# A graph convolution's message split moved from VectorE to ScalarE, and VectorE's round put in another order

**Profiler page.** The page is one execution under the profiler, slowest core; times in us unless marked ns, Lnnn a source line. Parts: engine busy times, 40 slices in busy tenths (PEclk is TensorE's granted clock), DMA queues, the critical chain, the costliest instruction groups (busy, mean ns, idle before and its releaser), DMA issues. The chain is left out here.

```text
span 14918.7 us, 359971 instructions
## 1 busy us (share of the span) xinstructions
PE 12468.4 (84%) x110861; PEld 10534.1 (71%) x110861; DVE 10695.1 (72%) x31178; ACT 2889.3 (19%) x4769; POOL 10587.7 (71%) x11087
## 2 busy tenths in 40 slices
PE   3999999959999999699999999997687787877775
PEld 3999999949999999566666666665465566655653
DVE  7999999959999999777777777776655555555555
ACT  0000000000000000133333333333211111111112
POOL 5766666666666666577777777776677777777775
PEclk9999999979999999699999999998767767676676
DMA  3222222232222222255656656565455555555552
GB/s 108 50 49 49 48 48 49 49 68 48 49 49 48 48 49 48 61 169 173 177 173 174 175 173 176 173 175 159 116 146 143 145 142 145 146 142 145 142 145 62
DMA packets 1875633, 1652.83 MB, mean 111 GB/s; under 512 B 1263771, under 2 KB 1493887, under 8 KB 1874063
## 3 DMA queue, kind: packets, MB, share of 16 engines
q10 hardware_dynamic: 820104, 850.52, 17.2%
q1 hardware_dynamic: 699024, 520.30, 12.5%
q0 software_dynamic: 355872, 276.24, 10.9%
HBM read 1034.84 MB, written 622.36 MB: 111 GB/s over the span
## 5 line engine op out<-in xcount | busy, mean ns | idle before, releaser
L985 POOL DMA_INDIRECT s_gt<-ta_d,s_ix x6448 | 6116.7, 949 | 2096.6 <-issue 1944.6
L877 PE MATMUL pair<-g_part,g_Oh 128*128 128x224 bf16 x50778 | 5001.3, 259 | 600.3 <-DVE g_sel L789 413.0
L877 PEld LDWEIGHTS pair<-g_part,g_Oh 128*128 128x128 bf16 x50778 | 4814.4, 98 | 670.5 <-issue 559.9
L772 POOL DMA_INDIRECT g_gt<-ys_d,g_ix x2015 | 1932.9, 959 | 888.5 <-issue 510.1
L772 POOL DMA_INDIRECT g_gt<-xs_d,g_ix x2015 | 1935.1, 960 | 859.3 <-issue 546.1
L689 DVE TENSOR_TENSOR s_P<-psw,dlT 128x1024 f32<-128x1024 f32 x403 | 492.9, 1223 | 1558.1 <-PE psw L1184 1546.2
L818 DVE TENSOR_SCALAR g_Oh<-g_dl,iog 128x384 bf16<-128x384 f16 x5642 | 1484.6, 331 | 52.2 <-DMA g_dl<-hp_d 38.8
L856 ACT ACTIVATE g_sg<-psw 128x384 f32<-128x384 f32 x806 | 395.9, 491 | 5259.6 <-PE psw L889 5259.6
L1162 PE MATMUL pair<-ident,s_gt 128*128 128x128 f32 x3224 | 633.2, 331 | 924.0 <-DMA s_gt<-ta_d,s_ix 923.7
L1184 PEld LDWEIGHTS psw<-s_R,s_P 128*128 128x128 f32 x6448 | 1070.7, 250 | 345.1 <-issue 345.1
L1162 PEld LDWEIGHTS pair<-ident,s_gt 128*128 128x128 f32 x3224 | 449.0, 168 | 1056.0 <-issue 628.7
(11 more groups left out here) (335 smaller groups left out, 14992.4 us busy)
## 6 DMA issues: line engine op xcount, KB each, us to landing
s_dl<-dl_d SPq DMA_DIRECT2D x404, 512.0 KB
seg_d<-s_sg ACTq DMA_DIRECT2D x403, 512.0 KB
seg_d<-g_sg ACTq DMA_DIRECT2D x806, 192.0 KB
s_Bw<-tb_d ACTq DMA_DIRECT2D x3224, 48.0 KB
s_Bw<-tb_d SPq DMA_DIRECT2D x3224, 48.0 KB
s_gt<-ta_d,s_ix POOLq DMA_INDIRECT x6448
e_d<-s_rT ACTq DMA_DIRECT2D x403, 256.0 KB
s_z<-e_d ACTq DMA_DIRECT2D x403, 256.0 KB
```

The costliest lines, as they stand in the source:

```text
L772: eng.indirect_dma_start(out=gt[k][:, s, :], out_offset=None, in_=table[:, :], in_offset=bass.IndirectOffsetOnAxis(ap=ix[k][:, s:s + 1], a ...
L877: last = eng.matmul(near_out(k, t), Oh[k][:, g, 128 * t:128 * t + 128], part[n][:, g, :, :].rearrange("p f l -> p (f l)"), start=g == 0 an ...
L985: eng.indirect_dma_start(out=gt[k][:, s, :], out_offset=None, in_=ta_d[:, :], in_offset=bass.IndirectOffsetOnAxis(ap=ix[k][:, s:s + 1], ax ...
```

**Timings so far.**

- time, median of 3 runs: 14926.93 us (14926.06 to 14927.07)
- profiled execution, first to last instruction (span): 14918.7 us
- what the median has beside that span: 8.2 us
- busy share of the span: PE, PEld, DVE, ACT, POOL: 84%, 71%, 72%, 19%, 71%
- loop g1: first and last copy of sums by ACT begin: 279.6, 3044.9 us
- loop g2: the same: 3281.4, 6063.1 us
- DVE busy, 1400 to 3000 us: 1450.4 of 1600 us
- PE busy, the same stretch: 1479.5 of 1600 us
- POOL busy, the same stretch: 1109.6 of 1600 us
- ACT busy, the same stretch: 113.5 of 1600 us

**Task.**

```python
norm = dis[r] * ew * dis[c]
xw = x @ W.T
msg = xw[r] * norm[:, None]
out = jax.ops.segment_sum(msg, c, num_segments=num_nodes)
return out + b
```

**Modification.** On DVE the two casts of the split and their drains go. ACT makes both casts (`activation(..., ACT.Copy)`), ahead of its copy of sums in each step. DVE's step gets another order: index copy, `chosen`, weights, four of the seven `Oh` instructions, first subtraction, the other three, second subtraction, `P`. Three semaphores tie the two engines: `v_r` (R is made), `v_rest` (rest is made), `a_part` (a cast is made, two per group).

```diff
@@ -697,6 +697,7 @@
         v_p, p_seg, a_seg, a_h, p_pre, p_x, a_sq, v_ln, v_msg = [
             mark(f"e_{n}") for n in ("vp", "pseg", "aseg", "ah", "ppre", "px", "asq", "vln", "vmsg")]
         v_pt, p_rt, v_sum = [mark(f"e_{n}") for n in ("vpt", "prt", "vsum")]
+        v_r, v_rest, a_part = [mark(f"e_{n}") for n in ("vr", "vrest", "apart")]
         p_u, v_red, v_tab = [mark(f"e_{n}") for n in ("pu", "vred", "vtab")]
         p_pe, a_he, p_xe, a_sqe, v_lne, p_zt, a_zt = [
             mark(f"e_{n}") for n in ("ppe", "ahe", "pxe", "asqe", "vlne", "pzt", "azt")]
@@ -795,39 +796,39 @@
                         eng.reduce_sum(gt[k8][:, GA:G, :], own[:, :, :, :], axis=AX.X)
                         eng.drain()
 
-                    def message_parts(eng, k):
-
-                        eng.tensor_copy(Rp[k][:, :, 0, :], R[k][:, :, :])
-                        eng.drain()
-                        eng.tensor_tensor(rest[:, :, :], R[k][:, :, :], Rp[k][:, :, 0, :], ALU.subtract)
-                        eng.drain()
-                        eng.tensor_copy(Rp[k][:, :, 1, :], rest[:, :, :])
-                        eng.drain()
-                        return eng.tensor_tensor(Rp[k][:, :, 2, :], rest[:, :, :], Rp[k][:, :, 1, :], ALU.subtract)
+                    def expanded(h, t, first, end):
+
+                        for g in range(first, end):
+                            last = eng.tensor_scalar(Oh[t % 2][:, g, :], dl[h][:, t % 2 * XP * 128:(t % 2 + 1) * XP * 128],
+                                                     iog[:, g:g + 1], None, ALU.is_equal)
+                        return last
 
                     def step(j, i, b):
+                        k, k8 = (b - L_LN) % 2, (b - L_LN) % 8
+                        t = b - L_PT
+                        h = (t // 2) % 2
                         if stage(j, 0):
                             landed(eng, s_g, GA, i, b, 5)
                             eng.tensor_copy(ix[(b + 3) % 8][:, :], srcT[:, bass.ds((j + 3) * G, G)]).then_inc(v_ix.sem, 1)
-                        if stage(j, L_PT):
-                            t = b - L_PT
-                            h = (t // 2) % 2
-                            eng.wait_ge(s_dl[h].sem, (i * 2 + t // 4 + 1) * 16 + s_dl[h].base)
-                            done(eng, p_u, j, L_PT + 2)
-                            for g in range(GN):
-                                last = eng.tensor_scalar(Oh[t % 2][:, g, :], dl[h][:, t % 2 * XP * 128:(t % 2 + 1) * XP * 128],
-                                                         iog[:, g:g + 1], None, ALU.is_equal)
-                            last.then_inc(v_pt.sem, 1)
                         if stage(j, L_LN):
-                            k, k8 = (b - L_LN) % 2, (b - L_LN) % 8
                             chosen(j, k, k8)
                             done(eng, p_seg, j, L_LN + 2)
                             landed(eng, s_g, GA, i, b, L_LN)
                             eng.tensor_tensor(R[k][:, :, :], gt[k8][:, :, :],
                                               bc(ew[:, bass.ds((j - L_LN) * G, G)].rearrange("p (s o) -> p s o", o=1), [128, G, FG]),
-                                              ALU.mult)
-                            eng.drain()
-                            message_parts(eng, k).then_inc(v_msg.sem, 1)
+                                              ALU.mult).then_inc(v_r.sem, 1)
+                        if stage(j, L_PT):
+                            eng.wait_ge(s_dl[h].sem, (i * 2 + t // 4 + 1) * 16 + s_dl[h].base)
+                            done(eng, p_u, j, L_PT + 2)
+                            expanded(h, t, 0, 4)
+                        if stage(j, L_LN):
+                            halves(eng, a_part, j, L_LN, 1)
+                            eng.tensor_tensor(rest[:, :, :], R[k][:, :, :], Rp[k][:, :, 0, :], ALU.subtract).then_inc(v_rest.sem, 1)
+                        if stage(j, L_PT):
+                            expanded(h, t, 4, GN).then_inc(v_pt.sem, 1)
+                        if stage(j, L_LN):
+                            halves(eng, a_part, j, L_LN, 2)
+                            eng.tensor_tensor(Rp[k][:, :, 2, :], rest[:, :, :], Rp[k][:, :, 1, :], ALU.subtract).then_inc(v_msg.sem, 1)
                             onehot(eng, P[k], columns, j - L_LN).then_inc(v_p.sem, 1)
                     drive(eng, step, L_LN)
 
@@ -849,6 +850,13 @@
                     warm(eng)
 
                     def step(j, i, b):
+                        if stage(j, L_LN):
+                            k = (b - L_LN) % 2
+                            done(eng, v_r, j, L_LN)
+                            done(eng, p_seg, j, L_LN + 2)
+                            eng.activation(Rp[k][:, :, 0, :], R[k][:, :, :], ACT.Copy).then_inc(a_part.sem, 1)
+                            done(eng, v_rest, j, L_LN)
+                            eng.activation(Rp[k][:, :, 1, :], rest[:, :, :], ACT.Copy).then_inc(a_part.sem, 1)
                         if stage(j, L_SEG):
                             k = (b - L_SEG) % 2
                             done(eng, p_seg, j, L_SEG)
@@ -892,8 +900,9 @@
                     drive(eng, step, L_SEG)
 
                 in_block(nc, {"gpsimd": pool, "vector": dve, "scalar": act, "tensor": pe, "sync": sp})
-                for m in (v_p, p_seg, a_seg, v_pt, v_msg, p_u, v_red):
+                for m in (v_p, p_seg, a_seg, v_pt, v_msg, p_u, v_red, v_r, v_rest):
                     m.passed(NIST)
+                a_part.passed(2 * NIST)
                 v_ix.passed(NIST + 3)
                 v_tab.passed(1)
                 for k in range(8):
```

**Outcome.** Run time went down by 3.1%.

| | before | after |
|---|---|---|
| time, median of 4 runs | 14927.0 us | 14457.4 us (14454.6 to 14459.6) |
| ratio | | 0.9685 (95%: 0.9671 to 0.9699) |
| span of the profiled execution | 14918.7 us | 14452.8 us |
| mean round of the loops, g1 and g2 | 6.879, 6.920 us | 6.293, 6.240 us |

The forecast was 14433, within 14395 to 14590; 470 us were gained where 494 were forecast. Spans differ by 465.9 us.

A forecast was written before the change was run, and what follows sets the result against it. DVE was taken to bound both loops; freed, POOL and PE follow. Gains of 224 and 278 us less 8 for tails make 494, so the span becomes 14424.7, plus 8.2 to the median 14433 us, range 14395 to 14590.

The forecast's parts named there:

- DVE's round: In both loops, DVE's round falls from 6.90 us to 6.09, between 5.95 and 6.45, below PE and POOL.
- the slots of the two casts: In DVE's round, removing both casts saves 0.30 and 0.31 us, together 0.61, leaving 6.29.
- the 0.14 for the waits: In DVE's round, two added waits for ACT cost 0.07 us each, with bounds of zero and 0.25 each.
- The drains' credit: Behind R and rest in DVE's round, removing drains shrinks the slots by 0.16 and 0.18 us, 0.34 in all.
- ACT's answers hidden: In DVE's round, ACT's answers of 0.37 us, 0.6 with waits, are covered by one-hots of 1.0 and 0.75 us.
- Who is next: In the loops, POOL at 6.316 us a round and PE at 6.24 set the pace once DVE falls below them.
- 224 less half of 8: First loop: POOL's gathers, 1.263 us apart, end it at 2821 instead of 3045.4, gaining 224 us, less 4 for tails.
- The 4 us for tails: At each loop's end, ACT's answers lack cover in the last four rounds, costing 4 us a loop, 8 together.
- My end of g2: Second loop: 2039 gathers 1.263 us apart from 3209.9 end at 5785, PE at 5786, instead of 6063.6; gain 278 us.
- Signs of being wrong: In the profile after: idle before subtractions, Oh releasing PE, DVE's round above 6.3, gathers above 1.05 us, loop clock under 1.0.

The follow-up runs named there:

- Experiment 1: Changed kernel with ACT still making both casts, but all seven one-hots first, so nothing covers ACT's answers: 0.9973 of the kernel before.
- Experiments 4: Changed kernel with four of a round's five gathers, the fifth tile's rows left zero: 0.9612 of the kernel before, 14380 us.
- experiment 6: Changed kernel with two of a round's seven one-hots made, the other five left zero: 0.9636 of the kernel before, 14408 us.
- experiment 7: Changed kernel with all seven one-hots together behind R, and the second subtraction behind P: 0.9679 of the kernel before, 14463 us.
- experiment 5: Kernel before the change with four of a round's five gathers, the fifth tile's rows left zero: 0.9963 of the kernel before.

**Why the prediction was right, and where it was 24 us too hopeful.**

- *DVE's round.* 5.95 to 6.45 with 6.09 taken. After: 6.344 less 0.21 of waits is 6.13. Experiment 1 gives 6.12 from the other side. Right in sum, and so were the slots of the two casts; of the two terms behind the sum, the next point shows that the drains' was too large, so the 0.14 for the waits or another term was too large as well, by 0.05 to 0.1 us. That these offset each other is luck.
- *The drains' credit.* Put back, they cost DVE about 0.2 to 0.25 us a round against 0.34 credited. The two slots themselves did shrink as credited: in the timeline above 0.21 us behind `R` and 0.20 behind `rest`, against 0.37 and 0.39; why the round gives back less was not tried. `P` starts 0.20 us behind the start of a subtraction of 0.28 us without a drain between them. The Trainium skill (VectorE: DVE Perf Modes, The DRAIN you can't avoid) has it that the next operation does not start until the pipe is empty and that chaining without semaphores does not avoid this, but also that a next operation that is not held starts earlier. The trace agrees with the second and not with the first, and the prediction set only the first against its credit. In time the credit decided next to nothing, since DVE had to spare what it brought.
- *ACT's answers hidden.* Shown: no idle ahead of the subtractions, and 0.4 us more at each changed nothing. With no cover the same answers cost 0.38 each, as worked out (0.37).
- *Who is next.* POOL in g1, PE in g2 with POOL's last 24 gathers behind it. Experiments 4 and 6 show POOL, both by about what it was priced at. POOL's wait for `v_msg` is gone in g1, and next to nothing in g2.
- *The 28 us that the span fell short of 494.* Rows of both kernels at the hand-over to the next phase give it loop by loop. Before:

```profile
3047.85 5.14 PE L1291 MATMUL pair<-ident,ahead 128*48 128x128 f32 x24 [3.00 <-PEq L37]
```

After:

```profile
2831.09 0.94 POOL L715 DMA_INDIRECT ahead<-seg_d,lidx  x1 [0.30 <-issue]
...
2837.21 5.18 PE L1300 MATMUL pair<-ident,ahead 128*48 128x128 f32 x24 [29.86 <-PEq L37]
```

g1: 3047.85 - 2837.21 = 210.6 us gained where 220 were forecast (224 less half of 8). POOL's distance is 1.269 to 1.270, not 1.263: 2015 x 0.0065 = 13 us. Where POOL is last the next phase begins 5.2 us behind it (2832.0 to 2837.2), where ACT was last 2.4 us (3045.4 to 3047.85): 3 us. The 4 us for tails weren't seen, since POOL ends behind them, and POOL began 1.4 us earlier (244.2 against 245.6). g2: phase to phase 3018.2 us before and 2771.5 after, 246.7 gained where 274 were forecast: the distance again (1.271 us there), about 16 us, the same 3 less 4 us, and the stall of 7.2 + 6.0 us at the start of g2, where POOL had run into its full lead of eight groups and stood until DVE, which waited 37.6 us for `dl`, began. My end of g2 counted 2039 gathers from the first without it, though the trace of the kernel before shows the same stall:

```profile
3262.19 1.63 POOL L772 DMA_INDIRECT g_gt<-ys_d,g_ix  x1 [8.39 <-DVE g_ix L811]
...
3275.34 0.94 POOL L772 DMA_INDIRECT g_gt<-ys_d,g_ix  x1 [6.52 <-issue]
```

This is the one term left out that could have been read beforehand. Outside the loops 8.6 us came on top, unexplained.
- *What I called unmoved.* "Splitting the seven one-hots in four and three moves no other work" held (experiment 7).
- *Signs of being wrong that did come.* The one-hots hold up PE in 18 of 205 rounds (5.5 us), gathers reach 1.065 us in g1 where 1.05 was the limit, and the clock was 0.88 from 250 to 300 us. ACT's casts take 0.31 us, not 0.25 to 0.3. The gathers are in the distance above; PE is not last in g1, so what it lost there costs nothing at the end of the loop.

Open: why a gather's distance rose from 1.263 before (320 to 560 us) to 1.269. One-hots lengthen gathers (experiment 6), and DVE's shorter round puts more of them beside each gather; but from 320 to 560 us it made 246 for 191 gathers before and 266 for 190 after, 9% more, which by proportion is worth 0.001 of the 0.006 (an estimate). Of the gathers that begin inside this stretch, 24 of 190 took 1.0 us or longer before and 45 of 189 after, and their mean went from 0.956 to 0.964 us, so the rise is more gathers lengthened. Why twice as many, when those that overlap a one-hot rose only from 77 to 84, wasn't tried.

**What to carry to other kernels.**

To price a change that frees the bounding engine, find a stretch where the others run unhindered (here the first rounds of a loop, before a lead is filled) and work out each engine's end from its own pace, its start, its stalls and what it does last; the saving is the distance to the latest of these, not the work removed. Where work is moved to an idle engine in the middle of a dependent chain, look for as much unrelated work to put beside it as the answer takes: without it the move was worth 40 us here, with it 470. Read an engine's own work from a round that doesn't contain its waits, or the next experiment is mispriced by them.

**What the runs showed of the hardware.**

- The handover from DVE to ACT and back with a cast of 128 elements between them (0.31 us) keeps DVE idle for 0.38 us; ACT's copy of the sums follows a cast with their ends overlapping (experiment 1: cast at 2305.53 for 0.31 us, copy at 2305.74).
- Gathers and VectorE's work slow each other. A gather's mean distance is 1.254 us with two one-hots a round and 1.269 with seven; in the changed kernel, 1400 to 2600 us, the 387 gathers that overlap a one-hot took 0.989 us on the mean and the 560 others 0.944. The other way round, a one-hot there took 0.327 us with five gathers a round and 0.315 with four, while in the kernel before it was the second cast that got shorter without the fifth gather (experiment 5). The Trainium skill (SBUF — State Buffer, Who interferes with whom) has whoever comes later of VectorE's two-port modes and GpSimd blocked for the other's whole instruction. The trace agrees that they interfere; a gather lengthened by a whole one-hot of 0.33 us was not seen in the changed kernel, where the longest is 0.13 us above the median (1.072 in g2).
- With TensorE busy without a pause for 600 us the granted clock stayed at 1.00, the upper of its two levels (2.4 GHz). Windows of the changed kernel (us of the stretch, busy time by engine, granted clock, DMA share, GB/s):

```profile
300.00:600.00 300.00, 300.00 (x3416) 300.00 (x3414) 271.74 (x770) 53.44 (x145) 228.07 (x237) 1.00 0.22 54
600.00:900.00 300.00, 300.00 (x3416) 300.00 (x3414) 271.15 (x773) 53.43 (x145) 228.06 (x237) 1.00 0.22 54
```
